# Block 1's matmuls spread evenly over the fifteen score pairs of slot 0

### Which function is being tuned?

```python
x = x + attention(layernorm(x), Mq, Mk, Mv)        # 8 heads, K=64, V=128
x = x + ffn(layernorm(x), W, Wp, bp, sim, temp, Wd0..3, Wu0..3)
# attention: q = (x @ Mq).reshape(B, H, C, K); k, v likewise
#   w = softmax(einsum('bhik,bhjk->bhij', q, k) / 8, axis=2)
#   out = einsum('bhij,bhjv->bhiv', w, v).reshape(B, C, -1)
# ffn: x @ W.T + the winner of four low-rank experts, weighted by its softmax
```

### What was edited?

The 96 units of slot 0 (32 of keys and queries of block 1, 32 of U, 32 of V) went eight to each of pairs 1 to 12; now they go six or seven to each of pairs 1 to 15. The token means stay behind the ninth pair's share, and their bank turn comes before the first V; VectorE takes the variance of block 2 before the first V cast, and its first apply before the second.

```diff
-         0: ("K0", "K1", "Q0", "Q1", "U0", "U2", "U1", "U3", "V0", "N", "V1", "V2", "V3"),
+         0: ("K0", "K1", "Q0", "Q1", "U0", "U2", "U1", "U3", "N", "V0", "V1", "V2", "V3"),
...
-            def first_blocks(i):
-
-                if i < 4:
-                    next_block(0, 8 * i, 8)
-                elif i < 8:
-                    values(0, (0, 2, 1, 3)[i - 4], 0, "U")
-                else:
-                    next_block(0, 8 * (i - 4), 8)
+            def first_blocks(first, end):
+
+                for n in range(first, end):
+                    if n < 32:
+                        next_block(0, n, 1)
+                    elif n < 64:
+                        values(0, (0, 2, 1, 3)[n // 8 - 4], 0, "U", n % 8, 1)
+                    else:
+                        next_block(0, n - 32, 1)
...
-                if 1 <= pair < 13:
-                    first_blocks(pair - 1)
+                if pair:
+                    first_blocks((32 * pair - 32) // 5, 32 * pair // 5)
...
             values(0, 1, 0, "U")
             values(0, 3, 0, "U")
+            first_variance(0)
             values(0, 0)
-            first_variance(0)
+            first_apply(2, 0)
             values(0, 1)
-            first_apply(2, 0)
             values(0, 2)
             first_apply(2, 1)
             values(0, 3)
```

### What did one profiled run look like?

How to read it: one execution, slowest core, us unless ns; L and a number is a source line. 1 busy time by engine, 2 the same in 40 slices (tenths; PEclk the granted TensorE clock), 3 DMA queues, 4 the chain that set the end, 5 groups by cost and what they waited for, 6 DMA issues and landing times.

```text
span 842.2 us, 17226 instructions; the slowest of 8 cores (837.8 to 842.2 us)
## 1 busy us (share of the span) xinstructions
PE 807.5 (96%) x5126; PEld 436.1 (52%) x5190; DVE 508.0 (60%) x1128; ACT 616.4 (73%) x1291; POOL 203.0 (24%) x166
## 2 busy tenths in 40 slices
PE   3899999999999999999999999999999999999998
PEld 3445444454645555464555546455554645553556
DVE  4553476666665666666566666656666665446566
ACT  3686886777777777877777787777777777778821
POOL 0000131502323050232305023230502323052430
PEclk9797999999999999999999999999999999999999
DMA  8847320131302213130211313022131301103002
GB/s 248 180 133 162 64 105 9 51 115 51 111 3 101 64 51 114 51 113 1 101 63 52 113 51 114 1 101 63 51 113 51 114 1 51 64 1 151 14 38 100
DMA packets 13319, 66.05 MB, mean 78 GB/s; under 512 B 1968, under 2 KB 3504, under 8 KB 6320
## 3 DMA queue, kind: packets, MB, share of 16 engines
q1 hardware_dynamic: 11472, 59.89, 20.4%
q0 software_dynamic: 1760, 5.08, 3.8%
HBM read 49.33 MB, written 16.78 MB: 78 GB/s over the span
## 4 chain that ended last, share of the span: by engine, by line
PE 91%; issue 3%; ACT 2%; DMA 2%; DVE 1%; SPq 0%; ACTq 0%; DVEq 0%
PE ps_x L558 16%; PE ps_o L600 13%; PE ps_m L575 13%; PE ps_o L598 13%; PE ps_m L699 13%; PE ps_m L669 7%; PE ps_m L651 6%; PE ps_m L633 4%; DMA s_E<-wq 2%; PE ps_m L704 2%; ACT s_E L1548 1%; PE ps_m L615 1%; PE ps_o L749 1%; PE ps_m L718 0%; ACT s_wq L1636 0%
## 5 line engine op out<-in xcount | busy, mean ns | idle before, releaser
L1548 ACT ACTIVATE s_E<-ps_x 128x1024 bf16<-128x1024 f32 x512 | 520.8, 1022 | 166.2 <-PE ps_x L560 165.0
L600 PE MATMUL ps_o<-s_E,s_vs 128*128 128x512 bf16 x512 | 194.0, 379 | 4.6 <-issue 2.9
L598 PE MATMUL ps_o<-s_E,s_vs 128*128 128x512 bf16 x464 | 176.9, 381 | 0.9 <-DVE s_vs L1041 0.9
L699 PE MATMUL ps_m<-s_h,s_wwt 128*128 128x256 bf16 x960 | 121.5, 273 | 0.1
L575 PE MATMUL ps_m<-s_wv,s_h1T 128*128 128x512 bf16 x497 | 118.8, 379 | 2.6 <-issue 2.1
L482 POOL TENSOR_TENSOR s_xsq<-s_x 128x1024 f32<-128x1024 f32 x15 | 28.4, 1892 | 375.8 <-DVE s_x L1229 375.8
L699 PEld LDWEIGHTS ps_m<-s_h,s_wwt 128*128 128x128 bf16 x960 | 90.4, 98 | 26.1 <-issue 13.5
L1548 ACT ACTIVATION_READ_ACCUMULATOR s_E<-ps_x 128x1 f32 x512 | 102.2, 200 | 0.0
L558 PE MATMUL ps_x<-s_qn,s_kn 64*128 64x512 bf16 x256 | 99.9, 390 | 1.6 <-ACT s_qn L1613 0.8
L558 PE MATMUL ps_x<-s_qn,s_ks 64*128 64x512 bf16 x256 | 97.1, 379 | 4.1 <-ACT s_E L1548 3.7
L560 PE MATMUL ps_x<-s_qn,s_ks 64*128 64x512 bf16 x256 | 100.0, 391 | 0.0
(11 more groups left out here) (144 smaller groups left out, 1022.4 us busy)
## 6 DMA issues: line engine op xcount, KB each, us to landing
s_x<-xt SPq DMA_DIRECT2D x15, 1024.0 KB, 6.0
y<-s_x SPq DMA_DIRECT2D x15, 1024.0 KB, 4.2
s_xg<-xn SPq DMA_DIRECT2D x14, 1024.0 KB, 5.0
s_ks<-s_kn SPq DMA_DIRECT2D x30, 128.0 KB, 3.7
s_wwt<-wk SPq DMA_DIRECT2D x2, 1024.0 KB, 11.3
s_E<-wq SPq DMA_DIRECT2D x2, 1024.0 KB, 19.4
s_wv<-wv POOLq DMA_DIRECT2D x2, 1024.0 KB, 11.7
s_wwt<-wwt POOLq DMA_DIRECT2D x1, 2048.0 KB, 19.4
```

The source lines that it names most:

```text
L598: e.matmul(ps_o[:, 0:512], w, et[:, 0:512], start=(i % 16 == 0), stop=(i % 16 == 15))
L600: e.matmul(ps_o[:, 512:1024], w, et[:, 512:1024], start=(i % 16 == 0), stop=(i % 16 == 15)).then_inc(p_o, 1)
L699: e.matmul(out[:, o * 256:(o + 1) * 256], wwt[:, w0:w0 + 128], h2[:, d * 256:(d + 1) * 256], start=(d == 0), stop=False)
L1548: e.activation(etile(g), ps_x[g % 2][:], AF.Exp, bias=0.0, scale=SCALE, accum_out=spart[b % 2][:, i:i + 1]).then_inc(a_e, 1)
```

### What were the times without the change?

| what | value |
|---|---|
| median of 3 runs (lowest, highest) | 843.81 us (843.55, 844.85) |
| the profiled execution's own time | 843.78 us |
| its span, slowest core (all cores) | 842.2 us (837.8 to 842.2) |
| PE, ACT, DVE, POOL busy | 96%, 73%, 60%, 24% |
| chain that ended last | PE 91%, issue 3%, ACT 2%, DMA 2%, DVE 1% |
| start of score pairs 2, 8, 10, 11, 15 of slot 0 | 38.04, 53.10, 58.14, 61.35, 72.55 us |
| first scores of slot 1; second pair | 76.18; 80.67 us |
| granted clock, 65-70, 70-75, 75-80, 80-85, 85-90 us | 1.00, 0.58, 0.50, 0.89, 1.00 |

### Faster or slower?

Run time went up by 1.1%.

| what | before | after |
|---|---|---|
| runs compared | 843.33 to 844.85 us | 852.98 and 854.06 us |
| ratio to the kernel before, 95% interval | | 1.0114 (1.0090 to 1.0139) |
| span of the slowest core (all cores) | 842.2 us (837.8 to 842.2) | 851.3 us (847.0 to 851.3) |
| score pair 11 of slot 0 starts | 61.35 us | 65.47 us |
| first scores of slot 1; its second pair | 76.18; 80.67 us | 82.66; 88.11 us |

The account below looks back on a forecast made before the run. TensorE was taken to bound the kernel (91% of the chain of waits). Gains and waits summed to 1 to 2 us slower with the clock up, 2.5 us more if gaps drop it; forecast 846.1 us, range 843.3 to 849.0.

Parts of the forecast that it names:

- 2.4 us of idle ahead of the means: Block 2's token means, slot 0: TensorE could issue at 54.5 us, but statistics and third-tile cast hold them until near 57.
- some 3 us ahead of pair 11: Slot 0: pair 11's scores need exp 20, which ScalarE holds for the late variance; TensorE idles some 3 us.
- 1.8 us ahead of the keys of block 2: End of slot 0: block 1's fourth value tile ends in pair 15; its cast and two transposes delay the keys some 1.8 us.
- some 4 us won: Slot 0: pairs 1 to 9 nearer ScalarE's exp time, full work in the last pairs keeping the clock up; some 4 us.
- 2.5 us more: Extra loss if the two gaps between 54.5 and 62.5 us in slot 0 drop the clock.
- The sum with the clock up: Net of gains and waits through block 2's keys if the clock stays up: 1 to 2 us slower.
- the keys' end at 81.4 us against 80.7: Block 2's keys, after waiting some 1.8 us, end near 81.4 us, against 80.7 before the change.
- block 0's second value tile: Slot 0: claimed to end in pair 8, near 51.8 us, ahead of VectorE's cast and block 2's statistics.
- the variance, put at 61 us: Block 2's variance follows the fourth value tile, after pair 10's scores: ready near 61 us against 59.5.
- pair 11, put at 62.5 us: Slot 0: pair 11's scores, waiting for exp 20, start at 62.5 us against 61.35.

### Why was the prediction right in its direction and wrong in its size?

The forecast was 846.1 us, 843.3 to 849.0, slower by 0.3%; the kernel became 1.1% slower.

- **The main cause.** Spread over fifteen pairs, block 0's second and later value tiles end later, while the token means of block 2 on TensorE and the first norm of block 2 on ScalarE keep their places. VectorE does the cast that frees the means' bank only after 3.8 us of statistics, and the variance only after the cast of the fourth tile. TensorE stands still for 2.4 us and then for 3.3 us (3.7 with the wait of the second scores) in the middle of slot 0, and its clock falls to half. In the changed kernel, with only ScalarE's norm moved four exps later, the ratio went from 1.0114 to 1.0032; with the means one pair later too, to 0.9980. So undoing these two waits gives back 11.3 us of a kernel of 843.7, more than the 9.6 us lost.
- **The measure.** The times hold falls of the clock that lie outside the changed code, so the shares are read from the traces, from the scores of pair 1 of slot 0 to the second pair of slot 1, as the mean of the eight cores: 44.9 us before, 52.6 us changed, 48.4 us changed with TensorE's gaps filled by matmuls that nobody reads (the granted clock stays 1.00), 47.4 us changed with the norm four exps later, 43.6 us with the means one pair later too. Of the 7.7 us, 4.2 are the clock and 3.5 are there with the clock up.
- **The waits: right.** Forecast were 2.4 us of idle ahead of the means, some 3 us ahead of pair 11 and 1.8 us ahead of the keys of block 2. The trace has 2.37, 3.27 and 1.91 us.
- **The clock: the step that failed.** The prediction said that full work in the last pairs should keep the clock up, some 4 us won, and set "2.5 us more" for the case that the two gaps drop it. The first half came true: with the gaps filled, pairs 11 to 15 took 14.6 us, against 14.5 before on the mean, though they carry 16 units (3.7 us) more. But the clock was down behind both gaps on all eight cores (on four it fell at each, on four it stayed down from the first through the second), and it fell again at the third, the keys' own wait, which the sum priced at its length alone. On the slowest core, from 58 us into pair 12, seven units took 3.00 us in place of 1.68 and six took 2.74 in place of 1.47; with 0.7 us on pair 12's six units and some 0.8 us on the scores of pairs 10 to 12 the fall in the middle cost about 4 us (1.3 + 1.3 + 0.7 + 0.8; 3.3 us on the mean of the cores), against 2.5. Then the keys took 3.01 us in place of 1.91, about 1.1 us (1.3 on the mean), against nothing. In the times, filling the three gaps gave back 6.2 us, give or take 2.6.
- **The sum with the clock up: too small as well.** It was stated as 1 to 2 us slower; with the gaps filled the kernel was 3.4 us slower than before (1.9 to 5.1) and the stretch 3.5 us longer. The recorded working does not give the 1 to 2 either: the keys' end at 81.4 us against 80.7 is 0.7 us. It leaves out the first scores of slot 1, which stand between 77.7 us and the keys' wait (0.5 us). It ends block 0's second value tile 17.0 us after pair 1's scores; the changed kernel took about 18.0, as thinner pairs saved less than assumed. So the variance, put at 61 us, came at 63.6, part of that by the clock, and pair 11, put at 62.5 us, came at 65.5, and at 63.6 with the gaps filled. And it starts from the core on which this stretch was longest before, 45.9 us against a mean of 44.9.
- **The range.** The forecast added 2.3 us to 843.8, so it counted only some 0.8 of the "2.5 us more". Even 1.5 us with the clock up and the whole 2.5 us give 847.8, and 849.0 was the upper bound; the measured parts are 3.4 and 6.2 us, 853.3 from 843.7. It treated a gap's price as its own length, with the clock as a possible extra.

The Trainium skill, "TensorE: Matmul & The Clock Gate", section "What's actually happening", says that the default state is the throttled one and that activity releases it. The trace of the changed kernel agrees: after the gap ahead of pair 11 the slowest core ran at 1.2 GHz from 66 to 72 us and, with matmuls following each other without a pause from 67 us on, at 2.4 GHz from 73 us on. Filling the gaps with matmuls whose results nobody reads kept 2.4 GHz on all eight cores.

Open: 7.7 us of the 9.6 us are in the edited stretch. Of the rest, 1.75 us on the slowest core are the further fall of the clock near 165 us, on three of the eight cores. Nothing near it was changed, and it is absent (1.00 on all eight cores from 140 to 200 us) in the profiles of the kernel before and of the four kernels made from the changed one; whether the change brings it, or chance, was not tested. The time of the changed kernel rests on two runs. Nor was it tried what moving the norm alone would do to the kernel before, where ScalarE already waited 1.50 us for the variance, so how much of the final gain is due to the spreading is not settled. The change also put the means' bank turn and the variance ahead of block 1's first value tile; what these two moves are worth by themselves was not tried either.

### What carries over to other kernels?

When work is spread more thinly in front of a chain of small steps on other engines (cast, statistics, means, norm), move those steps along with it. From the start of the cast of block 0's second value tile to the means TensorE left 7.2 us before the change (50.75 to 57.92 us); afterwards it was ready for them 2.8 us after that cast began, while statistics and casts took VectorE some 5 us. And the in-order exp engine behind it turned a late variance into a stall of everything. Price idle gaps of TensorE like these as the gap plus the slow matmuls behind it; here gaps of 2.4, 3.7 and 1.9 us brought 4.2 us more on the mean of the cores. To tell the two apart, fill the gap with matmuls that nobody reads: what comes back is the clock's share. Measure it between two points around the edit on every core, since falls elsewhere also move the whole time.

### What did the runs show of the hardware?

- In the changed kernel with the norm moved four exps later, the same gap of 1.91 us at the end of slot 0 was followed by slow keys on seven of eight cores (3.2 to 3.5 us) and by keys at full clock on core 4 (1.91 us). In the same run the gap ahead of the means was followed by a fall on seven cores and by none on core 2 (1.00 from 50 to 65 us). The same work, another outcome by core.
- The clock fell on cores 4 and 6 at the start of slot 1 even where the keys waited for nothing, after a pair that held only scores and 15-column products (block 1's matmuls spread over fourteen pairs); before the change, with three such pairs at the end of slot 0, it had fallen on all eight cores by the last of them.
- With nothing else changed, 31 extra matmuls of 512 columns made the changed kernel faster: ratio to the kernel before 1.0041 in place of 1.0114, 6.2 us.
- The granted clock of one core can rise in a gap and fall again behind it: in the changed kernel it was 0.50 from 59 to 61 us, 1.00 from 62 to 65 us and 0.50 from 66 to 72 us on core 3, and 0.50 from 59 through the same gap to 68 us on core 7.
